# Another home for the third x tile, another order of loads and stores in an eight-core DeltaNet layer

**Trace summary.** How to read it: one execution, slowest core, us unless ns; L and a number is a source line. 1 busy time by engine, 2 the same in 40 slices (tenths; PEclk the granted TensorE clock), 3 DMA queues, 4 the chain that set the end, 5 groups by cost and what they waited for, 6 DMA issues and landing times.

```text
span 3686.6 us, 48022 instructions; the slowest of 8 cores (3668.6 to 3686.6 us)
## 1 busy us (share of the span) xinstructions
PE 3633.5 (99%) x17760; PEld 1683.3 (46%) x17760; DVE 1586.3 (43%) x2397; ACT 855.5 (23%) x895; POOL 560.6 (15%) x358
## 2 busy tenths in 40 slices
PE   8899999999999999999999999999999999999999
PEld 3444444444444444444444444444444444444444
DVE  0112112111266644454444544566445454454447
ACT  1132232323044312322223223213101011010012
POOL 1340340430100022231413315000000000000000
PEclk9899999999999999999999999999999999999999
DMA  8999588595544556896877757428112021120212
GB/s 139 235 265 247 192 222 223 199 229 181 136 154 185 224 218 219 236 256 213 243 223 251 233 201 242 183 83 269 46 63 93 30 83 44 59 93 31 83 66 99
DMA packets 122450, 616.70 MB, mean 167 GB/s; under 512 B 29296, under 2 KB 33520, under 8 KB 86512
## 3 DMA queue, kind: packets, MB, share of 16 engines
q1 hardware_dynamic: 66352, 285.77, 23.5%
q10 hardware_dynamic: 41760, 277.37, 22.2%
q0 software_dynamic: 14112, 50.50, 8.9%
HBM read 525.66 MB, written 134.23 MB: 179 GB/s over the span
## 4 chain that ended last, share of the span: by engine, by line
PE 94%; DMA 3%; POOL 1%; ACT 1%; issue 1%; DVE 0%; ACTq 0%; DVEq 0%; POOLq 0%; SPq 0%
PE pr L871 21%; PE pb L871 21%; PE pb L892 11%; PE pr L892 11%; PE pr L722 11%; PE pr L727 11%; PE pr L795 6%; DMA xt<-xt 1%; ACT s L540 1%; DMA w<-wa 1%; DMA w8g<-s 1%; DMA stripf<-wf 0%; DMA sx<-xt 0%; PE pr L695 0%; PE pb L769 0%
## 5 line engine op out<-in xcount | busy, mean ns | idle before, releaser
L871 PE MATMUL pr<-xq,gu 128*128 128x512 f16 x2048 | 475.3, 380 | 6.0 <-ACT p L550 5.9
L722 PE MATMUL pr<-xt,w 128*128 128x512 bf16 x1984 | 447.7, 385 | 32.3 <-DMA xt<-xt 31.1
L871 PE MATMUL pb<-xq,gu 128*128 128x512 f16 x2048 | 473.3, 379 | 0.0
L540 ACT ACTIVATE s<-stripf 128x2048 fp8e4<-128x2048 f32 x192 | 366.4, 1908 | 457.6 <-POOL s L283 188.2
L727 PE MATMUL pr<-w,xt 128*128 128x512 bf16 x2048 | 454.1, 380 | 4.5 <-ACT u L566 4.5
L892 PE MATMUL pr<-wd,p 128*128 128x512 fp8e4 x2048 | 452.5, 379 | 0.0
L892 PE MATMUL pb<-wd,p 128*128 128x512 fp8e4 x2048 | 452.5, 379 | 0.0
L278 POOL TENSOR_TENSOR s<-s 128x1024 fp8e4<-128x1024 fp8e4 x64 | 128.3, 2005 | 1566.8 <-ACT s L540 1566.8
L871 PE MATMUL pr<-sum_t,gu 128*128 128x512 f16 x1536 | 352.8, 379 | 0.7 <-DVE u L1037 0.7
L871 PE MATMUL pb<-sum_t,gu 128*128 128x512 f16 x1536 | 352.4, 379 | 0.0
L871 PEld LDWEIGHTS pr<-xq,gu 128*128 128x128 fp8e4 x2048 | 200.5, 98 | 249.1 <-issue 9.0
(11 more groups left out here) (85 smaller groups left out, 2588.7 us busy)
## 6 DMA issues: line engine op xcount, KB each, us to landing
stripf<-wf ACTq DMA_DIRECT2D x192, 1024.0 KB, 7.0
gu<-w8g SPq DMA_DIRECT2D x128, 896.0 KB, 5.0
w8g<-s ACTq DMA_DIRECT2D x64, 896.0 KB, 4.6
w<-wa POOLq DMA_DIRECT2D x80, 512.0 KB, 41.2
wd<-w8d SPq DMA_DIRECT2D x64, 512.0 KB, 7.7
xt<-sx SPq DMA_DIRECT2D x12, 2048.0 KB, 22.3
w8d<-s ACTq DMA_DIRECT2D x32, 512.0 KB, 7.7
xin<-x SPq DMA_DIRECT2D x16, 1024.0 KB, 4.8
```

What stands on the lines that cost most here:

```text
L540: e.activation(out, src, AF.Sign, saturate=False).then_inc(a_sg, 1)
L722: mm = e.matmul(pr[j][:, :], wbuf[blk % 6][:, j * 2048 + dc * 128:j * 2048 + (dc + 1) * 128], xt[par][:, dc * 512:(dc + 1) * 512], start=( ...
L871: mm = e.matmul(ffn_bank(is_u, k)[:, :], w[:, a * 1024 + d * 128:a * 1024 + (d + 1) * 128], x[:, d * 512:(d + 1) * 512], start=(d == 0 and ...
```

**Old kernel.**

| | before |
|---|---|
| time, median of 3 runs | 3679.23 us |
| profiled execution, its own time | 3688.56 us |
| its span, slowest core | 3686.6 us |
| TensorE (PE) busy | 3633.5 us, 99% |
| VectorE (DVE) busy | 1586.3 us, 43% |
| ScalarE (ACT) busy | 855.5 us, 23% |
| GpSimd (POOL) busy | 560.6 us, 15% |
| DMA queues, share of 16 engines | q1 23.5%, q10 22.2%, q0 (GpSimd's) 8.9% |

**Computes.**

```python
# x: (8, 2048, 2048), one batch element for each core
q, k, v = heads(x @ Wq), heads(x @ Wk), heads(x @ Wv)        # 16 heads of 128
u = sigmoid(heads(x @ Wb)) * v
for each chunk of 64 tokens:                                  # linear attention
    att = tril(qq @ kk.T)
    o = att @ uu + qq @ state ;  state = state + kk.T @ uu
x = layernorm(x + concat(o) @ Wo)
xq = quantize_int8_like(rms_norm(x))
p = silu(xq @ sign(Wg).T) * (xq @ sign(Wu).T)                 # 8192 wide
y = layernorm(x + p @ sign(Wd).T)
```

**Modification.** x 2 is loaded into weight slot 5 instead of an x slot, without a wait; weight block 5 waits until x 2 has been used and spilled. From x 3 on the x slots change sides, and the output projection's tiles with them. The spills of x 0 to x 3 come at later points. Two of the later weight blocks of a group are loaded one in each of two steps. At the start, two columns of (0, 0) are done by quarters of x 0, with two weight pieces loaded ahead of it. Units from number 38 on are stored by GpSimd. For the first quad, the copy and the sums stand earlier among the last layer-norm operations.

```diff
+        def x_home(m):
+            if m == 2:
+                return wbuf[5]
+            return xt[m if m < 2 else (m + 1) % 2]
...
+        def unit_out(n):
+            if n < NSA // 2:
+                return s_so[n % 2], 16 * (n // 2 + 1)
+            return s_sf[n % 2], 16 * ((n - NSA // 2) // 2 + 1)
...
         def gpsimd_program(e):
             def load_x(m):
-                if m >= 2:
-                    e.wait_ge(t_proj, n_proj(m - 2, 3, 3))
-                    e.wait_ge(s_xsp[m % 2], 16)
+                if m == 3:
+                    e.wait_ge(t_proj, n_proj(0, 3, 3))
+                    e.wait_ge(s_xsp[0], 16)
...
             def load_w(i):
                 if i >= 6:
                     e.wait_ge(t_proj, n_consumed(i - 6))
+                elif i == 5:
+                    e.wait_ge(t_proj, n_proj(2, 3, 3))
+                    e.wait_ge(s_xsp[2], 16)
...
+            def store_late_unit(n):
+                ei, r = n // 12, n % 12
+                if r < 8:
+                    e.wait_ge(g_s[2], ei * 8 + r + 1)
+                    e.wait_ge(g_s[3], ei * 8 + r + 1)
+                    e.dma_start(w8g[ei * 8 + r], s8[n % 2][:, :].bitcast(BF16)).then_inc(s_sf[n % 2], 16)
+                else:
+                    e.wait_ge(a_sg, 2 * n + 2)
+                    e.dma_start(w8d[ei * 4 + r - 8], s8[n % 2][:, 0:4096].bitcast(BF16),
+                                ).then_inc(s_sf[n % 2], 16)
+
             load_w_piece(0, 0)
+            load_w_piece(0, 1)
             load_x(0)
-            for c in range(1, 4):
-                load_w_piece(0, c)
+            load_w_piece(0, 2)
+            load_w_piece(0, 3)
...
-                    if m % 4 == 3 and w and m + w + 2 < 20:
+                    if m % 4 == 3 and w in (1, 2) and m + w + 2 < 20:
                         load_w(m + w + 2)
-                    elif m % 4 == 0 and w == 0:
-                        load_w(m + 5)
+                    elif m >= 5 and m % 4 in (1, 2) and w == 0 and m + 3 < 20:
+                        load_w(m + 3)
                 if m == 1:
                     load_x(3)
                     load_w(4)
+                if m == 2:
                     load_w(5)
             for n in range(units, NUNIT):
                 sums(n)
+                if n >= NSA // 2:
+                    store_late_unit(n)
...
         (sync_program)
+                if m == 0:
+                    e.wait_ge(t_proj, n_proj(1, 2, 3))
+                    spill_x(0)
+                if m == 2:
+                    e.wait_ge(t_proj, n_proj(2, 0, 0))
+                    spill_x(1)
+                    e.wait_ge(t_proj, n_proj(2, 1, 0))
+                    spill_x(2)
+                if m == 3:
+                    e.wait_ge(t_proj, n_proj(3, 0, 0))
+                    spill_x(3)
...
             def sign_strip(i):
-                if half == 0 and n and 2 * n != NSA:
-                    store_unit(n - 1)
                 src = strip_f[strip_home(i)][:, :]
                 e.wait_ge(s_si[strip_home(i)], 16 * n_strip(i))
-                if n >= 2 and half == 0:
-                    e.wait_ge(s_so[n % 2], 16 * (n // 2))
+                if half == 0 and 0 < n < NSA // 2:
+                    store_unit(n - 1)
+                if half == 0 and (2 <= n < NSA // 2 or n >= NSA // 2 + 2):
+                    e.wait_ge(*unit_out(n - 2))
...
         (scalar_program, layer norm of row block b)
+                if b == NB - 1:
+                    copy_p1(0)
                 e.wait_ge(v_nmr, b + 1)
                 e.activation(xin[par][:, :], xin[par][:, :], AF.Identity,
...
-                if b == NB - 1:
-                    copy_p1(0)
                 e.wait_ge(v_sc, b + 1)
...
-            def q_by_quarter():
+            def q_by_quarter(m, js):
                 for c in range(4):
-                    e.wait_ge(s_xp[1][c], 16)
-                    for j in range(4):
+                    e.wait_ge(s_xp[m][c], 16)
+                    for j in js:
+                        if c == 0 and m == 0:
+                            e.wait_ge(s_wp[0][j], 16)
...
+                if (m, w) == (0, 0):
+                    q_by_quarter(0, (0, 1))
+                elif (m, w) == (1, 0):
+                    q_by_quarter(1, (0, 1, 2, 3))
...
         (vector_program, ln1_scales: after the maximum of the last row block)
+                if b == NB - 1:
+                    quad_c22(0, ffn_bank(0, 1), ffn_bank(0, 3))
...
+            def quad_sums(n, b1, b2):
+                e.wait_ge(t_gu, 7 * n + 2)
+                e.wait_ge(a_p1, n + 1)
+                e.tensor_tensor(u2_sb[:, :], b1[:, :], p1_sb[:, :], op=ALU.add).then_inc(v_u2, 1)
+                e.wait_ge(t_gu, 7 * n + 3)
+                e.drain()
+                e.tensor_tensor(u3_sb[:, :], b2[:, :], u2_sb[:, :], op=ALU.add).then_inc(v_u3, 1)
...
         (between the statistics and the scales of the last row block)
+                if b == NB - 1:
+                    quad_sums(0, ffn_bank(0, 1), ffn_bank(0, 2))
                 ln1_scales(b)
```

More of the change, by code:

```diff
@@ L92, in build @@
         isbc = at("isbc", 1024, F32, D0 + 16384)
-        ot = [at(f"ot_{i}", 8192, BF16, B0 + i * 16384) for i in range(2)]
+        ot = [at(f"ot_{i}", 8192, BF16, B0 + (1 - i) * 16384) for i in range(2)]
         xin = [at(f"xin_{i}", 2048, F32, F0 + i * 8192) for i in range(2)]
@@ L127, in build @@
         s_const = sem("const_in")
-        s_x = [sem(f"x_in{i}") for i in range(2)]
+        s_x = [sem(f"x_in{i + 2}") for i in range(2)]
         s_xr = [sem(f"x_back{i}") for i in range(2)]
-        s_xsp = [sem(f"x_spilled{i}") for i in range(2)]
+        s_xsp = [sem(f"x_spilled{i}") for i in range(NT)]
         s_w = [sem(f"w_in{i}") for i in range(6)]
@@ L145, in build @@
         s_si = [sem(f"strip_in{i}") for i in range(4)]
-        s_so = [sem(f"strip_out{i}") for i in range(2)]
+        s_so = [sem(f"unit_out{i}") for i in range(2)]
+        s_sf = [sem(f"late_unit_out{i}") for i in range(2)]
         s_gu = [sem(f"gu_in{i}") for i in range(NRING)]
@@ L249, in load_x @@
             def load_x(m):
-                if m >= 2:
-                    e.wait_ge(t_proj, n_proj(m - 2, 3, 3))
-                    e.wait_ge(s_xsp[m % 2], 16)
+                if m == 3:
+                    e.wait_ge(t_proj, n_proj(0, 3, 3))
+                    e.wait_ge(s_xsp[0], 16)
                 for c in range(4):
                     cs = slice(c * 2048, (c + 1) * 2048)
-                    e.dma_start(xt[m % 2][:, cs], xt_h[m][:, cs],
-                                ).then_inc(s_x[m % 2] if m >= 2 else s_xp[m][c], 16)
+                    e.dma_start(x_home(m)[:, cs], xt_h[m][:, cs],
+                                ).then_inc(s_x[m - 2] if m >= 2 else s_xp[m][c], 16)
             def load_w_piece(i, c):
@@ L386, in load_gu @@
                     e.wait_ge(s_ost, 16 * NM)
-                u = n // 8 * 12 + n % 8
                 if n < 64:
-                    e.wait_ge(s_so[u % 2], 16 * (u // 2 + 1))
+                    e.wait_ge(*unit_out(n // 8 * 12 + n % 8))
                 e.dma_start(gu_w[n % NRING][:, :].bitcast(BF16), w8g[n % 64]).then_inc(s_gu[n % NRING], 16)
@@ L399, in load_wd @@
                     if qq < NE:
-                        u = qq * 12 + 8 + dg
-                        e.wait_ge(s_so[u % 2], 16 * (u // 2 + 1))
+                        e.wait_ge(*unit_out(qq * 12 + 8 + dg))
                     e.dma_start(wd_w[dg][:, :].bitcast(BF16), w8d[qq % NE * 4 + dg]).then_inc(s_wd[dg], 16)
@@ L416, in load_acc, with spill_x, reload_x @@
                 e.dma_start(acc[tb][:, :], sh[b * 128:(b + 1) * 128, :]).then_inc(s_acc[tb], 16)
-            for m in range(NM):
[L419 to L427, removed]
-                if 3 <= m < NM - 1:
[L429 to L433, removed]
+            def spill_x(t):
+                if t < 2:
+                    for c in range(4):
+                        e.wait_ge(s_xp[t][c], 16)
+                else:
+                    e.wait_ge(s_x[t - 2], 64)
+                e.dma_start(sx[t], x_home(t)[:, :]).then_inc(s_xsp[t], 16)
+            def reload_x(m):
+                t = m % NT
+                if m == 4:
+                    e.wait_ge(t_proj, n_proj(1, 3, 3))
+                    e.wait_ge(s_xsp[1], 16)
+                else:
+                    e.wait_ge(t_proj, n_proj(m - 2, 3, 3))
+                if m == 5:
+                    e.wait_ge(s_xsp[3], 16)
+                e.wait_ge(s_xsp[t], 16)
+                e.dma_start(x_home(m)[:, :], sx[t]).then_inc(s_xr[(m + 1) % 2], 16)
+            for m in range(NM):
+                if m == 0:
[9 more added lines that the diff above has]
+                    spill_x(3)
+                if 3 <= m < NM - 1:
+                    e.wait_ge(t_proj, n_proj(m - 1, 3, 3))
+                    reload_x(m + 1)
                 if m == NM - 1:
@@ L644, in scalar_program @@
                                 strips += 1
```

(58 more changed lines are left out.)

**Outcome.** Change in run time: -0.18%.

The changed kernel took 3675.74 us, median of 21 runs, beside 3681.28 us for the kernel before in as many. The ratio of the two is 0.9982, with a 95% interval from 0.9975 to 0.999: some 6.6 us gained, where 22 were forecast. (Some of the 21 runs were disturbed, with a lower clock on some cores; the ratios and every time from here on leave such runs out, and the two medians are then 3673.94 and 3680.48 us.)

What follows compares the result with a forecast made beforehand. TensorE, busy for 99% of the span, bounds the kernel. Gains of 14.06 + 4 + 2 + 3.2 + 1.7 = 25 us, less 3 us for the counter-effect, give 3679.2 - 22 = 3657 us, range 3646 to 3670.

Steps and rivals of the forecast that it cites:

- The wait for x 2: Before (2,0): the third x tile lands some 40 us before it is needed, which removes 14.06 us.
- slow matmuls behind it: Behind the wait at (2,0): three slow groups, 25.4 us against 3 x 7.07, give about 4 us.
- The counter-effect: At (2,2), as it names it: a 20.90 us unit store holds ScalarE, up to 8 us wait; 3 us off.
- The start: First block: all matmuls of two columns follow the x pieces instead of one; an estimated 2 us of 17 us.
- The feed-forward: At its begin: copy and sums go earlier, 3.2 us; a second copy wait of 3.4 us, half counted, 1.7 us.
- The way to slower that the prediction named: GpSimd's stores delay signs ScalarE must finish before its copies; 58 late units cost TensorE 1.5 us each: 3744 us.

**Why the prediction was wrong.**

**Main cause.** Giving the third x tile a weight block's place freed TensorE of its wait for that tile, and then ScalarE held it in the same step. ScalarE evacuates the projections and, between them, turns weight strips into signs; a sign waits until the store of the unit two before it has left its buffer. With x 2 early, TensorE came to the first projection of the step, (2,0), at 136 us in place of 156, but the stores, issued while the DMA engines were full, took 25 and 32 us, and TensorE waited 12.5 to 13.6 us at (2,2) on every core. With a third unit buffer, all transfers kept, that wait was 1.48 us and the kernel took 3660 us (two runs) in place of 3674; with no signs in steps 2 and 3 it took 3652 us. That shows the hold, and that some 14 us of what x 2's new home had won were given back there. The starts of four projections tell it too, as medians of the eight cores, in us; (m, w) is projection w of step m:

| | before | after | after, third unit buffer |
|---|---|---|---|
| (0,1) | 51.8 | 48.8 | 48.7 |
| (2,0) | 148.9 | 135.9 | 135.8 |
| (2,2) | 183.0 | 179.0 | 167.3 |
| (5,0) | 339.2 | 336.3 | 326.1 |

At (2,0) the changed kernel is 13.0 us ahead, at (5,0) 2.9 us, which is what the start had given.

**The wait for x 2.** The prediction counted 14.06 us for the wait and 4 us for slow matmuls behind it. (Its 7.07 us "two groups later" stand three groups later; the 4 us are right.) Both went, but 14.06 us was the largest of eight cores in an execution that took 3688.56 us, 9 us over the median. On the other cores the same wait was 3.75 to 13.92 us, and the median of the eight is 8.5 us. Core 7 of the kernel before, in PE's timeline:

```profile
141.75 8.37 PE L722 MATMUL pr<-xt,w 128*128 128x512 bf16 x32 [3.75 <-DMA xt<-xt]
```

A wait that differs from core to core by a factor of almost four, as this one does, should be sized by all cores.

**The counter-effect: the step that failed.** The prediction saw the mechanism: with (2,0) earlier, a chain through a unit store would meet TensorE, "up to 8 us" in place of 4.52, and it took off 3 us. (It names the place (2,2); the 4.52 us are at (2,3).) It kept the store at the 20.90 us of the trace before and the chain at 48 us. But the change also put the spills of x 1 and x 2 beside it, and the store took 32.11 us: from the first sign of the step to (2,3) the chain took 59.1 us (140.41 to 199.53) where it took 48.0 before (161.38 to 209.33). It also looked at one store only: another store, 25 us long, came first and held TensorE at (2,2), and one of 27.40 us followed a step later. On the slowest core the waits are 12.96 + 2.67 + 4.00 + 1.50 us, with 2.57 + 1.42 us of slow matmuls (9.64 against 7.07 us, 5.04 against 3.62 us): 25.1 us, against 4.52 + 1.68 us before. That is 18.9 us given back, where 3 us were taken off. With the spills at their old points the wait at (2,2) was 5.2 to 6.6 us and the kernel took 3669 us: they are about half of that wait. The engines stayed full then too: from 163 to 188 us GpSimd's queue, with the loads of x and weights, held 52.3% of them and ScalarE's, with strips and unit stores, 49.5%. Which of these makes the other half was not tried.

**The start.** Counted at 2 us, it gave 3.0 us by the medians above. Between the slowest cores of the two traces it is 5.0 us (49.08 in place of 54.06), but 2.5 of these are the clock on that core: its 64 matmuls of (1,0) took 16.50 us before, at a granted clock of 0.86 and then 0.81 of full speed, so partly at the lower of its two levels, and 13.98 us after, at 1.00. Only two of the eight cores had this before; the others took 13.98 us there too.

**The feed-forward.** Counted at 3.2 + 1.7 us. The first quad's waits, 2.5 us on every core and 0.7 us on three, are gone, and so is the second wait for the copy that seven cores had; a wait of 1.61 us at the second quad is new, on all cores. From the first feed-forward matmul to the start of the last group of down products the eight cores take 2426.0 us each, against 2428.6 to 2436.0 us before, 2429.7 in the median. The 3.7 us are about the size forecast. The way to slower that the prediction named, 1.5 us lost with each unit that GpSimd stores, did not come: this part is shorter on every core.

**What the measured gain is.** With x 2 back in its old place, and its spills and weight order with it, the kernel took 3672.48 us, against 3673.94 with the whole change, and reached the feed-forward at 1224.9 us against 1225.2. So the part the change was largest in gave nothing net, and the 6.6 us come from elsewhere. Between the two profiled executions the median core gains 3.0 us at the start, 3.7 us in the feed-forward and 2.2 us between (5,0) and the feed-forward. There a wait of 1.2 us for VectorE, on every core before, is gone; the prediction had no term for it, and its reason was not tried.

**What stays open.** The kernel before did not gain from the third buffer (ratio 0.9996), nor from a later start of the signs (1.0016): there the waits came back as waits for weight blocks, 8.01 us at most, and behind other unit stores of 25 us. With the third buffer on both sides the change brings (5,0) forward by 12.6 us, and with the later start of the signs on both sides by 12.5 us, so without the hold in step 2 x 2's new home is worth some 10 us up to there. What it is worth in the whole time is open, because the order of the weight blocks may count as well, and that was not tried alone.

**What to carry to other kernels.**

When a tile comes earlier, follow the engines it releases to the next thing they share: here the engine that evacuates also waits for its own stores, and those stores are as long as the other transfers in flight make them. Size a DMA on a path by what will be in flight after the change, not by its length before, and size a wait by all cores and by an execution near the median. An engine that evacuates accumulators should not wait in order for a store: a third buffer took 13 us of such a wait down to 1.5 us, and the strip behind it became the next limit.

**What the runs showed of the hardware.**

The length of one and the same store, 896 KB from ScalarE's queue, followed the load of the DMA engines more strongly than the prediction took it. Over the whole run of the kernel before its median to landing is 4.6 us, the last number of this row of its page:

```profile
w8g<-s ACTq DMA_DIRECT2D x64, 896.0 KB, 4.6
```

In the full stretch it took 20.90 us, and 32.11 us in the changed kernel with the spills beside it. From 150 to 200 us three queues shared the engines of the changed kernel with 40.2, 37.8 and 22.4%. The Trainium skill says in "DMA: Bandwidth & Descriptors", section "Issuing engines are not separate DMA queues", that transfers from ScalarE, SyncE and GpSimd run on the same 16 engines and interleave; the three shares, 100.4% together, agree with it.
